# Cross-attention on one core: the query projection of batches 2 to 15, made transposed for pairs of batches by split f32r products

**Trace summary.** One profiled execution on the slowest core, in us unless ns is written; L12 is line 12 of the kernel. 1 busy time (PEld: TensorE's weight loads), 2 busy tenths in 40 slices (PEclk: granted clock), 3 DMA queues, 4 the chain that ended last, 5 costly groups with the idle time before them and its releaser, 6 DMA issues.

```text
span 212.1 us, 6904 instructions
## 1 busy us (share of the span) xinstructions
PE 204.3 (96%) x1589; PEld 191.7 (90%) x1589; DVE 181.0 (85%) x1147; ACT 169.0 (80%) x554; POOL 149.3 (70%) x255
## 2 busy tenths in 40 slices
PE   7898999999999999999999999999999999998984
PEld 8877989999999999999999999999999999987972
DVE  4547798989979797979989797979899797999893
ACT  2548979898979888888979798888889698887721
POOL 6125018298896969697896969696987969697870
PEclk9999999999999999999999999999999999999998
DMA  5624363838373564637384645536283746442101
GB/s 134 148 68 116 65 192 76 226 66 236 68 218 92 157 161 120 189 89 216 60 233 82 195 115 154 152 106 199 55 245 72 205 106 174 98 125 65 46 5 46
DMA packets 41580, 27.45 MB, mean 129 GB/s; under 512 B 8513, under 2 KB 39898, under 8 KB 41562
## 3 DMA queue, kind: packets, MB, share of 16 engines
q1 hardware_dynamic: 40922, 26.81, 48.3%
q10 hardware_dynamic: 640, 0.43, 0.8%
HBM read 10.06 MB, written 1.43 MB: 54 GB/s over the span
## 4 chain that ended last, share of the span: by engine, by line
PE 82%; DVE 5%; POOL 4%; SPq 3%; ACT 2%; issue 2%; DMA 1%; POOLq 0%; DVEq 0%
PE main_ps L974 15%; PE main_ps L976 15%; PE probsT_ps L956 14%; PE pa L946 9%; PE score_ps L1010 8%; PE pb L1038 4%; PE pb L1050 3%; PE pa L1066 2%; SPq L378 2%; PE main_ps L891 2%; POOL rnorm L511 2%; PE pa L886 2%; PE pa L1058 2%; DVE junk L734 1%; PE probsT_ps L886 1%
## 5 line engine op out<-in xcount | busy, mean ns | idle before, releaser
L629 ACT ACTIVATE probs<-score_ps,negmax 128x124 f32<-128x124 f32 x320 | 92.2, 399 | 2.1 <-DVE negmax L799 1.9
L734 DVE CUSTOM_DVE_ANT_0 junk<-main_ps,probs 128x124 f32<-128x124 f32 x320 | 77.7, 280 | 2.0 <-PE main_ps L976 1.5
L974 PE MATMUL main_ps<-main_rhs,probsT 124*128 124x137 f32 x320 | 64.3, 282 | 0.7 <-DVE small L736 0.6
L976 PE MATMUL main_ps<-main_rhs,probsT 124*128 124x137 f32 x320 | 63.3, 279 | 0.0
L511 POOL TENSOR_TENSOR rnorm<-clamped,exponent 128x20 f32<-128x20 f32 x15 | 53.1, 3543 | 1.1 <-DVE clamped L719 1.1
L799 DVE TENSOR_REDUCE negmax<-score_ps 128x4 f32<-128x496 f32 x80 | 53.0, 663 | 0.0
L597 ACT ACTIVATE probsT<-probsT_ps 124x512 f32<-124x512 f32 x80 | 49.7, 621 | 4.0 <-PE probsT_ps L956 3.9
L974 PEld LDWEIGHTS main_ps<-main_rhs,probsT 124*128 124x128 f32 x320 | 49.0, 190 | 1.8 <-issue 1.4
L976 PEld LDWEIGHTS main_ps<-main_rhs,probsT 124*128 124x128 f32 x320 | 48.7, 188 | 0.0
L956 PE MATMUL probsT_ps<-ident_sb,probs 128*124 128x128 f32 x320 | 48.0, 272 | 0.0
L956 PEld LDWEIGHTS probsT_ps<-ident_sb,probs 128*124 128x124 f32 x320 | 38.4, 139 | 5.8
(11 more groups left out here) (162 smaller groups left out, 320.5 us busy)
## 6 DMA issues: line engine op xcount, KB each, us to landing
main_rhs<-g_stage SPq DMA_DIRECT2D x16, 660.0 KB, 4.1
vrep<-vip_d SPq DMA_DIRECT2D x13, 320.0 KB, 3.5
k_diag<-k_stack SPq DMA_DIRECT2D x60, 48.0 KB, 2.2
ctxT_sb<-ctxT SPq DMA_DIRECT2D x16, 124.0 KB, 3.3
k_diag<-k_stack SPq DMA_DIRECT2D x60, 32.0 KB, 2.0
xT_sb<-xT SPq DMA_DIRECT2D x16, 80.0 KB, 2.5
xn_sb<-xn SPq DMA_DIRECT2D x15, 80.0 KB, 2.3
out<-out_sb SPq DMA_DIRECT2D x15, 80.0 KB, 3.7
```

Source lines behind the costliest of these rows:

```text
L629: last = act.activation(probs[p][:, h, :], score_ps[(p * G + g) % 2][:, j * TOK:j * TOK + T], ACT.Exp, bias=negmax[p][:, h:h + 1])
L734: dve.tensor_tensor_reduce(junk[:, 2 * r + a, :], u, probs[wb][:, h, :], 1.0, 0.0, ALU.mult, ALU.add, norm2[wb][:, h:h + 1])
L974: pe.matmul(main_ps[r][:, 0:MAIN], probsT[mp][:, 2 * r, :], blk[:, RW - MAIN:RW], start=True, stop=True)
L976: pe.matmul(main_ps[r][:, MAIN:2 * MAIN], probsT[mp][:, 2 * r + 1, :], blk[:, 0:MAIN], start=True, stop=True).then_inc(s_main, 1)
```

**Old kernel.**

- median of 3 runs: 214.64 us (214.06 to 214.72)
- span of the profiled execution: 212.1 us; its own time lies among the three above
- TensorE (PE) busy: 204.3 us, 96%
- VectorE (DVE) busy: 181.0 us, 85%
- ScalarE (ACT) busy: 169.0 us, 80%
- GpSimd (POOL) busy: 149.3 us, 70%
- granted TensorE clock: 9 tenths or more in 39 of 40 slices
- DMA moved: 27.45 MB, mean 129 GB/s
- chain that ended last: PE 82%, DVE 5%, POOL 4%, DMA queue's issues (SPq) 3%, ACT 2%, issue 2%

**Computes.**

```python
# B=16 batches, S=128 rows, C=160, H=20 heads of D=8; 124 text tokens and 4 image tokens, E=256
q = heads(x @ W_q)                                    # 128 x 8 per head
k_t, v_t = heads(text @ W_k), heads(text @ W_v)
probs_t = softmax(q k_t^T * D**-0.5)
text_out = probs_t v_t
k_ip, v_ip = heads(image @ W_k_ip), heads(image @ W_v_ip)
qsem = l2norm(probs_t @ text)                         # per head, 128 x 256
sem = qsem @ l2norm(image)^T
probs_ip = softmax(q k_ip^T * D**-0.5 + 0.5 * sem) * mask[s]
out = (text_out + probs_ip v_ip) @ W_out + b_out + x
```

**Modification.** Q of batches 2 to 15 is no longer projected into rows and turned. For a pair m of batches (2m and 2m+1), x arrives already transposed (xq, 2 x 128 rows by 256 columns, its last 32 channels four times over), ScalarE rounds it, and GpSimd and VectorE make the residues. TensorE projects it with the weights as the stationary operand, in two halves x (even and odd channels) of 80 rows: five f32r products of 256 columns each, one half per window up to window 11. ScalarE and VectorE round the result into qT_split; two DMAs per pair write it to DRAM with each row doubled, and one DMA per window reads it back as q_stack, one batch ahead. Batches 0 and 1 keep the old way. The order of the four terms in the stacks changes from (d, a) to (m, a, x) for K too. The loop is gone: all 16 windows are written out on every engine.

```diff
         def windows(eng, window):
-            for w in range(4):
+            for w in range(B):
                 window(w, w % 2, w // 2, w)
-            with eng.Fori(2, B // 2 - 1) as i:
-                for p in range(2):
-                    window(i * 2 + p, p, i, None)
-            for w in range(B - 2, B):
-                window(w, w % 2, w // 2, w)
+        def halves(w, g):
+            if w in (0, 1):
+                return [(w + 1, g - 2 + w)] if g in (2 - w, 3 - w) else []
+            m, x = (w + 4) // 2, w % 2
+            return [(m, x)] if g == 0 and m < B // 2 else []
+        def splits(w):
+            if w == 0:
+                return [2]
+            m = (w + 5) // 2
+            return [m] if w % 2 == 1 and m < B // 2 else []
...
@@ DMA queue, ahead of window 0 @@
+            sp.dma_start(wq4_sb[:, :, :, :], wq4).then_inc(s_wq4_in, 16)
+            sp.dma_start(xq_sb[1][:, :, :], xq[1]).then_inc(s_xq_in[1], 16)
+            sp.dma_start(xq_sb[0][:, :, :], xq[2]).then_inc(s_xq_in[0], 16)
...
+            def q_stores(m):
+                wait(sp, s_qT_hi, 2 * m)
+                wait(sp, s_qT_lo, 2 * m)
+                for x in range(2):
+                    sp.dma_start(q_d[m * 2 + x].rearrange("g (m a c) s -> (g m) a (c s)", a=2, c=4),
+                                 qT_split[m % 2][:, x, :, :, :].bitcast(F32).rearrange("p x c s -> p (x c s)").unsqueeze(
+                                     1).broadcast_to([CH, 2, 4 * S])).then_inc(s_q_store[x], 16)
...
@@ DMA queue, window: near its start @@
-                    wait(sp, s_q_mm, b + 1)
-                    sp.dma_start(xT_sb[p][:, :, :], xT[b + 2]).then_inc(s_xT_in[p], 16)
+                if has(w, ahead=1) and w != 0:
+                    wait(sp, s_q_store[n], 16 * (i + p))
+                    wait(sp, s_ctx_mm, b + 2)
+                    sp.dma_start(q_stack[n][:, :, :].bitcast(F32),
+                                 q_d[b + 1].rearrange("g r s -> r g s")).then_inc(s_q_load[n], 16)
...
+                if w % 2 == 0 and (w + 6) // 2 < B // 2:
+                    x_load((w + 6) // 2)
...
@@ DMA queue, window: after k_diag, k_split and main_rhs @@
+                if w == 0:
+                    q_stores(1)
+                if w % 2 == 1 and (w + 3) // 2 < B // 2:
+                    q_stores((w + 3) // 2)
...
@@ GpSimd, window, between centred and ip_exp_half @@
+                for m in splits(w):
+                   xq_residue(m)
...
@@ ScalarE, ahead of window 0 @@
+            act.activation(wq4_hi[:, :, :, :], wq4_sb[:, :, :, :], ACT.Copy, scale=SCALE).then_inc(s_wq4_hi, 1)
+            xq_rounded(1)
...
+            def xq_rounded(m):
+                wait(act, s_xq_in[m % 2], 16 * ((m + 1) // 2))
+                wait(act, s_qT_mm, 2 * (m - 2))
+                act.activation(xq_split[m % 2][:, 0:2, :], xq_sb[m % 2][:, :, :], ACT.Copy).then_inc(s_xq_hi, 1)
+            def qT_rounded(m, x):
+                wait(act, s_qT_mm, 2 * m - 1 + x)
+                for q in range(2):
+                    wait(act, s_q_store[q], 16 * (m - 2))
+                act.activation(qT_split[m % 2][:, :, x, 0, :], pb[0:CH, 2 * S:4 * S].rearrange("p (b s) -> p b s", s=S),
+                               ACT.Copy).then_inc(s_qT_hi, 1)
@@ ScalarE, window @@
-                    if g == 3 and has(w) and has(w, ahead=1):
+                    if g == 3 and w == 0:
                         wait(act, s_qT, b + 2)
                         act.activation(q_stack[n][:, 0:G - 1, :].rearrange("r g t -> r (g t)"), pa[:, :],
                                        ACT.Copy).then_inc(s_qst03, 1)
-                    if g == 4 and has(w) and has(w, ahead=1):
+                    if g == 4 and w == 0:
                         wait(act, s_kq4, b + 2)
                         act.activation(q_stack[n][:, G - 1, :], pb[:, TOK:TOK + S], ACT.Copy).then_inc(s_st4, 1)
-                    if g == 0 and has(w, ahead=1):
+                    if g == 0 and w == 0:
                         wait(act, s_q_mm, b + 2)
-                        act.activation(q_split[:, :, :, :, 0], doubled(pb[:, 0:C]),
-                                       ACT.Copy).then_inc(s_qhi, 1)
+                        act.activation(q_rows(0), q_doubled(pb[:, 0:C]), ACT.Copy).then_inc(s_qhi, 1)
+                    for m, x in halves(w, g):
+                       qT_rounded(m, x)
+                    if g == 0:
+                        for m in splits(w):
+                           xq_rounded(m)
...
@@ VectorE, ahead of window 0 @@
+            dve.wait_ge(s_wq4_hi, 1)
+            dve.scalar_tensor_tensor(out=wq4_lo[:, :, :], in0=wq4_sb[:, 0, :, :], scalar=SCALE, in1=wq4_hi[:, 0, :, :],
+                                     op0=ALU.mult, op1=ALU.subtract)
+            for lo in (32, 96):
+                rows = slice(lo, lo + 32)
+                dve.scalar_tensor_tensor(out=wq4_hi[rows, 1, :, :], in0=wq4_sb[rows, 1, :, :], scalar=SCALE,
+                                         in1=wq4_hi[rows, 1, :, :], op0=ALU.mult, op1=ALU.subtract).then_inc(s_wq4_lo, 1)
+            xq_mixed(1)
...
+            def xq_mixed(m):
+                wait(dve, s_xq_hi, m)
+                dve.tensor_tensor(xq_split[m % 2][64:128, 1, :], xq_sb[m % 2][64:128, 1, :],
+                                  xq_split[m % 2][64:128, 1, :], ALU.subtract).then_inc(s_xq_mix, 1)
@@ VectorE, window @@
-                    if g == 2 and has(w, ahead=1):
+                    if g == 2 and w == 0:
                         wait(dve, s_qhi, b + 2)
-                        dve.tensor_tensor(q_split[:, :, :, :, 1], doubled(pb[:, 0:C]),
-                                          q_split[:, :, :, :, 0], ALU.subtract).then_inc(s_qlo, 1)
+                        dve.tensor_tensor(q_rows(1), q_doubled(pb[:, 0:C]), q_rows(0), ALU.subtract).then_inc(s_qlo, 1)
+                    for m, x in halves(w, g - (1 if w < 2 else 2)):
+                       qT_residue(m, x)
+                    if g == 3:
+                        for m in splits(w):
+                           xq_mixed(m)
...
@@ TensorE @@
+            def project_q(m, x):
+                wait(pe, s_xq_lo, m)
+                wait(pe, s_xq_mix, m)
+                wait(pe, s_qT_lo, 2 * m - 2 + x)
+                if m == 1:
+                    pe.wait_ge(s_wq4_lo, 2)
+                steps = ((wq4_hi[:, 0, x, :], 0), (wq4_lo[:, x, :], 0), (wq4_hi[:, 1, x, :], 1), (wq4_hi[:, 0, x, :], 2),
+                         (wq4_lo[:, x, :], 2))
+                for k, (weights, piece) in enumerate(steps):
+                    mm = pe.matmul(pb[0:CH, 2 * S:4 * S], weights, xq_split[m % 2][:, piece, :], start=(k == 0),
+                                   stop=(k == len(steps) - 1))
+                mm.then_inc(s_qT_mm, 1)
...
+                            if w not in (0, 1):
+                                wait(pe, s_q_load[p], 16 * i)
...
-                    if g == 4 and has(w, ahead=1):
+                    if g == 4 and w == 0:
                         pe.matmul(pb[:, TOK:TOK + S], stacked(q_split, G - 1), ident_r_sb[:, :], start=True,
                                   stop=True).then_inc(s_kq4, 1)
-                    if g == (1 if w == 0 else 0) and has(w, ahead=1):
+                    for m, x in halves(w, g):
+                        project_q(m, x)
+                    if g == 1 and w == 0:
                         for c in range(2):
                             mm = pe.matmul(pb[:, 0:C], xT_sb[n][:, c, :], wq_scaled[:, c, :], start=(c == 0), stop=(c == 1))
                         mm.then_inc(s_q_mm, 1)
-                    if g == 2 and has(w, ahead=1):
+                    if g == 2 and w == 0:
                         for k in range(G - 1):
                             mm = pe.matmul(pa[:, k * S:(k + 1) * S], stacked(q_split, k), ident_r_sb[:, :],
                                            start=True, stop=True)
                         mm.then_inc(s_qT, 1)
```

More of the change, by code:

```diff
@@ L51, with xattn_program @@
 BANK = 512
-def xattn_program(nc, xT, xn, ctxT, ipT, ipn, smask, wq, wkv, wkvip, wout, ident, hmask, kip_d, vip_d, out):
+def xattn_program(nc, xT, xq, xn, ctxT, ipT, ipn, smask, wq, wq4, wkv, wkvip, wout, ident, hmask, kip_d, vip_d, q_d, out):
     with ExitStack() as ctx:
@@ L103, in xattn_program @@
         ipunitT = sb("ipunitT", [128, EC, B * NIP])
-        kip_split = sb("kip_split", [B * NIP, H, D, 2])
+        kip_split = sb("kip_split", [B * NIP, H, D // 2, 2, 2])
         vip_sb = sb("vip_sb", [B * NIP, C])
         xT_sb = two(sb, "xT_sb", [CH, 2, S])
+        wq4_sb = sb("wq4_sb", [128, 2, 2, CH])
+        wq4_hi = sb("wq4_hi", [128, 2, 2, CH], F32R)
+        wq4_lo = sb("wq4_lo", [128, 2, CH], F32R)
+        xq_sb = two(sb, "xq_sb", [128, 2, 2 * S])
+        xq_split = two(sb, "xq_split", [128, 3, 2 * S], F32R)
+        qT_split = two(sb, "qT_split", [CH, 2, 2, 2, S], F32R)
         xn_sb = two(sb, "xn_sb", [S, C])
@@ L112, in xattn_program @@
         v_stage = sb("v_stage", [T, C])
```

(111 more changed lines are left out.)

10 lines of the change are left out of this document (5 added, 5 removed).

**After the run.** New time over old: 1.0623, so slower.

The changed kernel takes 227.91 us (median of four runs, 226.59 to 230.60) against 214.35 us (the three runs above and a fourth of 213.48): a ratio of 1.0623, 95% interval 1.059 to 1.0655. The run of 230.60 us fell in a slower state and is left out of the ratio. The profiled execution took 226.59 us and spans 224.7 us. It is the fastest of the four and the only one at a mean granted clock of 1.000; the other three have 0.981 to 0.985. So the profile shows 12.6 us of the loss, and the rest, about a microsecond in the median, lies in executions without a profile.

What follows compares the result with a forecast made beforehand. The prediction took TensorE to bound the middle of the kernel, with a period of 11.82 us. Its terms summed as 214.6 - 6.3 + 0.8 + 1.3 + 0.6 = 211.0 us, range 208.2 to 213.8.

Steps and rivals of the forecast that it cites:

- TensorE's own sum: TensorE, windows 1 to 14: 14.7 us of Q products removed, 8.4 us added in fourteen halves, net -6.3 us.
- Whatever leaves TensorE's stream shortens the run nearly one for one: Windows 1 to 14: with TensorE always busy, removing 1.05 us of its work per window saves almost that much time.
- The middle: Windows 1 to 14: -6.3 us from TensorE, +0.8 us lost again as VectorE stays near 10.8 of about 11.4 us.
- The start: Ahead of window 0: rounding the weights and the first x on ScalarE and VectorE adds 1.3 us.
- The queue: DMA queue's serial issues, mostly in windows 1 and 2: Q load, x load and two stores add 0.6 us.
- The rival named: DMA queue becomes the bound, k_diag late in each window, period 11.9 us, run 216.5 us; chance of slower 0.10.

**Why the prediction was wrong.**

The forecast was 211.0 us, 3.6 us faster; the kernel became 13.6 us slower (227.91 against 214.35), 12.6 of them in the profile. The largest single cause is the place of one instruction. In windows 0 and 1 VectorE's residue of the new transposed Q stands one group behind the product, ahead of the norms and maxima, and ScalarE delivers its operand only behind the exponentials of the group before. VectorE waited 7.3 us for it in four places, and TensorE and ScalarE waited for VectorE. With these instructions moved behind the norms and maxima in window 1 alone, the kernel took 223.34 us (ratio 1.0443 instead of 1.0623), and window 1 12.58 instead of 15.79 us. With the move in both windows, the stretch from VectorE's first score to the start of window 2 took 22.4 instead of 27.5 us: 5.1 of the 12.6 us.

The time of the whole kernel does not show these 5.1 us by itself, because the DMA queue takes part of them back. With the move in both windows the kernel took 225.66 us (ratio 1.0535); with store and load of Q left out alone, 225.61 us (1.0579); with both, 219.92 us (1.0256). So the move is worth 0.9% with the store and load in place and 3.2% without them. The other large part, 4.7 us in windows 2 to 10, comes of two limits side by side, VectorE's residues and the store and load of Q: leaving out both took 3.9 us off these windows.

Step by step:

- **TensorE's own sum was sized rightly.** The products taken out were forecast at 1.05 us per window; in the chain of waits before they take 1.01 us. The five products of 256 columns were forecast at 0.60 us; in the chain of the changed kernel they take 0.59 us. TensorE's busy time fell by 0.7 us only (204.3 to 203.6), where the forecast takes 6.3 us of work away. Four transposes fill 0.60 us by their own rows and 0.44 us in the chain, so a product with nothing behind it counts as busy for some tenths more, and part of the lost time hides there; how much was not worked out.
- **"Whatever leaves TensorE's stream shortens the run nearly one for one" failed.** TensorE was busy 11.80 of 11.80 us, which shows that it was a limit, but not how near the next one was. With all work on Q left out for batches 2 to 15 the kernel took 208.20 us: 5.9 us gained where the rule gives 14.7. The windows stop at about 11.5 us. VectorE was busy 10.68 us of 11.80 before, and its wait for the first score of the window, some 0.9 to 1.3 us, comes on top: TensorE does its projections for K and V in that stretch. Without the Q work the wait was still 1.0 us per window, on top of 10.3 busy, and the chain of waits ran through TensorE (projections, first score, final projection) and VectorE in turn. The floor is read from these waits as busy time plus that wait; no run shortened either by itself to test it.
- **The middle: forecast -6.3 + 0.8 us, measured +4.7 in windows 2 to 10 and -0.9 behind them.** This is the largest miss: 9.3 us. VectorE got 0.42 us of residue of x in every second window on top of an exchange of 0.48 for 0.41, in a chain that had no room; the forecast had put its busy time near enough (10.8 us per window, measured 10.65 and 11.25 in turn), but not its wait. Windows with the residue of x took 12.6 to 12.8 us (13.6 where k_diag was late too), those without mostly 11.8 to 12.1. Without VectorE's residues windows 2 to 10 took 1.5 us less and the kernel no less (ratio 1.062), without store and load 1.2 us less (1.0579), without both 3.9 us less (1.0409). So two limits lay side by side, and each hid part of the other.
- **The start: forecast +1.3 us, measured +8.8 to the end of window 1.** The prediction counted what stands ahead of window 0. That part was near: VectorE took up the first score at 15.51 us instead of 13.29, 2.2 us later. It did not follow VectorE's order into windows 0 and 1, where the diff itself shows that they differ from the rest (two halves of Q per window, and g - 1 against g - 2). This is the step that cost most time: 5.1 us of waits that the forecast has no term for. The Trainium skill, in "TensorE: Matmul & The Clock Gate" (Architectural detail), says that ScalarE and VectorE execute strictly in order; the trace agrees, with VectorE idle 2.81 us ahead of a residue while the operands of the norms behind it stood ready.
- **The queue: forecast +0.6 us.** The gaps did shrink, from 0.2 to 0.05 us, but the issues stand back to back, and two stores take 2.1 us to issue. In the changed kernel this alone costs little: without store and load the ratio is 1.0579 instead of 1.0623, and their intervals overlap. Once the order is mended in both windows it costs 2.8% (ratio 1.0535 with store and load, 1.0256 without): in window 3 k_diag lands 3.67 us after its issue instead of 2.2, TensorE idles 2.06 us, and its clock falls. The Trainium skill, in "DMA: Bandwidth & Descriptors" (Two DMAs through the same engine are not ordered), asks that a DMA that depends on another be issued only after the first one's semaphore. The kernel does so, and everything behind the load is held up with it: the queue waits for the store 3.6 us in seven places in the changed kernel (1.2 us at most), and without VectorE's residues the chain of waits holds 4.32 us of one such store.
- **The rival named** (the queue becomes the bound, k_diag is late in each window, 216.5 us) had a real mechanism, but scores waited for k_diag in five places only, 2.9 us in sum. By itself it explains little of the loss; with the order mended it is worth 2.8%, against 3.2% for the order with store and load left out.

Open: with both orders mended and store and load left out the kernel is still 2.6% slower than before. By the marks, window 0 is 3.1 us longer, window 1 1.2, windows 2 to 10 3.5, and the rest 1.0 shorter. Of the 3.1, 1.7 lie ahead of VectorE's first score, and about 1.1 are no lasting cost: in this profile the clock had fallen to 1.2 GHz for part of window 0, which it had not in the same window of the run with store and load (10.9 against 9.8 us from the first score). How much of the 3.5 is GpSimd's new residue was not tried. The written-out loop gives 0.3%.

**What to carry to other kernels.**

Before moving work off the engine that is busy all through, take the next engine's busy time in a window and add the wait that it cannot avoid; in this kernel the gain ended there, by 11.5 us per window. When a step is passed between two in-order engines, look for what stands in front of the producer and behind the consumer, in the first rounds above all, where the order is often a special one; in window 1 moving the consumer behind the work of its group gave 1.8% here. Judge a suspected cost with the other one out of the way as well: two parts that gave 0.0 and 0.4% when left out alone gave 2.1% together.

**What the runs showed of the hardware.**

- At 2.4 GHz an f32r product of 256 columns takes 0.12 us in a stream (0.59 us for five), 128 columns 0.10 us, 512 columns 0.23 us.
- Idle time can be paid twice: after 2.06 us without work TensorE ran at 1.2 GHz from 52.8 to 56.1 us. The same can happen or not behind the same work: in four runs TensorE was busy 0.62 or 0.63 of the 2 us from 16 to 18 us; in two of them (window 1's residues moved; both windows' moved, without store and load) the clock then fell to 1.2 GHz, from 18.0 and from 18.6 us on, and in two (both windows' moved; store and load left out alone) it stayed at 2.4.
- The landing of k_diag, in us from issue, was 2.0 to 3.4 without the store and load of Q (three runs), and up to 4.5 with them; in the case of 3.67 us the DMA engines had been busy for 93% of the 2 us in which it was issued.
- VectorE's sum of two tiles of 128x160 (attn_out) took 0.31 to 0.32 us in the middle of the kernel before. In the run without residues, store and load it took 0.68 and 0.70 us in windows 5 and 7, and in the changed kernel 0.73 us in window 3, each time while GpSimd's residue of x ran (0.72 to 0.94 us). TensorE waits for this sum. Whether the one causes the other was not tested.
